# The last batch but one is finished between the last one's steps, and the regions' first rows enter through the matmul of the counts

## The chip, the cores and the metric

The kernel runs on one core of a Trainium2 chip. A core has four compute engines, TensorE (PE), VectorE (DVE), ScalarE (ACT) and GpSimd (POOL), and SyncE (SP), which issues DMAs. Each takes its own instructions in order, and they wait for each other by semaphores. The metric is the time on the device in microseconds, the median of several runs. Smaller is better.

## What is computed

One block of a gated cross-attention model in fp32. Every token of `x` (32 batches of 100 tokens, 256 wide) is normalized and attends with 16 heads of 16 to the 1444 context rows of its batch; the result is projected, normalized, scaled, and added to `x`. Then each token goes through one of 8 experts, the one with the largest router logit, weighted by a softmax over the two largest logits:

```python
x = x + tanh(g_xattn[0]) * xattn(layernorm(x), ctx_2048, mask, ...)   # delta is centred, scaled by 1/sqrt(var+eps), ln_gamma, ln_beta
h = layernorm(x)
logits = einsum('th,eh->te', h, router_w)
top_vals, top_idx = top_k(logits, 2)
expert, weight = top_idx[:, 0], softmax(top_vals)[:, 0]
out = silu(h @ gate_w[e].T) * (h @ up_w[e].T) @ down_w[e].T           # e = expert of the token
x = x + tanh(g_ffn[0]) * weight * out
```

## The kernel before

The work has three stages. First the queries of all 3200 tokens are made. Then a pipeline runs over the 32 batches: batches 0 and 1 are written out, batches 2 to 30 are a loop on each engine (`Fori(2, B - 1)`), batch 31 is written out again (`attend(B - 1, B - 2, B - 3, True)`). Last come the experts, 32 tiles of 128 tokens, each tile with one expert.

A batch has 12 units `u`, three for each of four chunks of its context. For a unit TensorE makes scores (`scores`, L1381), ScalarE takes exponentials (L1214), VectorE clips them (`clip`, L825), and TensorE weighs the values with them (`weigh_values`, L1402); keys and values of the next chunk are projected in between (L1312). The batch before (`p`) and the one before that (`q`) are finished in the same 12 units, a step here and there. The order on every engine is written out by hand. The steps of a finished batch, by their helper and line:

- context: `add_ctx` L831, `turn_ctx` L837, `denominators` L844 to L848, `scale_ctx` L857, `turn_back` L864 on VectorE; `project_ctx` L1428 on TensorE
- `keep_delta` L869, `moments_of_delta` L873 and L876, `centre_delta` L880 on VectorE, `root_of_delta` L626 and L629 on GpSimd
- `first_residual` L890, `moments_of_x1` L895 and L898 on VectorE, `root_of_x1` L633 and L635 on GpSimd, `keep_affine` L903 and L905 on VectorE
- router: `norm_x1` (ScalarE), `transpose_xn` L1411, `keep_xn` L1233 (ScalarE), `logits` L1417
- `keep_logits` L909, `choose_expert` L926 to L934, `second_best` L939 to L941, `exp_gap` (ScalarE), `weigh` L945 to L947
- place: `rank` L1422 and L1423 on TensorE counts, for each token, the tokens of its expert that came before: `tri` times this batch's `choice`, plus `ones_r` times `earlier`, the sum of all `choice` of the batches before. `find_slots` L952 to L957 adds `region_e`, the first row of each expert's region, masks with the choice and sums; `scatter` L649 on GpSimd writes the token's row there by an indirect DMA.

Behind batch 31 these steps of batch 30 (`q`) and of batch 31 (`p`) stand in a row of their own, the tail; then a table of the tiles is made (L1087 to L1100), SyncE loads the sorted rows, and the experts run. `first_residual` of batch 30 also waits for the scatter of batch 29, whose rows it overwrites. `earlier` is cleared (L1048) ahead of batch 0, with `side_set` counting three such memsets; TensorE waits for it in front of its loop, together with the 16 constants that GpSimd makes (`route_consts`).

## Time and profile before

| | |
|---|---|
| median of 3 runs | 1385.83 us (1385.07 to 1385.92) |
| the profiled execution, its own time | 1386.27 us |
| its span in the trace | 1384.5 us |
| TensorE matmuls busy | 1333.1 us, 96% of the span |
| VectorE busy | 1140.3 us, 82% |
| ScalarE busy | 969.2 us, 70% |
| GpSimd busy | 454.1 us, 33% |

Times in the trace count from the span's start. The queries end at about 44 us, the batches at 1277 us, the tail at 1302 us; the rest is the experts. The page gives the busy shares, the chain of work that ended last (each step followed back to what released it), and the costliest groups; the timeline gives single instructions with the idle time in front of them and what ended it. An engine's queue has rows of its own (PEldq for TensorE's). Busy shares of an engine that waits inside a stretch say little of what that stretch costs; for the tail the timeline is read.

### The profile page before, as it was taken

Reading aid. Unit: us, or ns where it says so; the run is one execution under the profiler, and the core shown is the slowest. Engines: PE = TensorE matmul, PEld = TensorE weight load, DVE = VectorE, ACT = ScalarE, POOL = GpSimd, SP = SyncE. Lnnn points to the kernel's source line nnn. Section 1 sums busy time; section 2 is a strip of 40 time slices with the busy share of each in tenths; the row PEclk is TensorE's granted clock in tenths of the full one; section 3 lists DMA queues with packets and bytes.
Section 4 is the critical chain, followed back from the end, with each engine's and each line's share of the span. In section 5 each row is a group of like instructions: output and inputs, shape, how many; then the busy total and the mean of one; then the engine's idle time right before and its main releaser. Section 6 shows DMA issues by size and latency. Waiting matters only on the chain.

```text
span 1384.5 us, 64530 instructions
## 1 busy us (share of the span) xinstructions
PE 1333.1 (96%) x26416; PEld 1207.4 (87%) x26416; DVE 1140.3 (82%) x2373; ACT 969.2 (70%) x1071; POOL 454.1 (33%) x568
## 2 busy tenths in 40 slices
PE   6999999999999999999999999999999999998596
PEld 5899988998988889898899999999999999997496
DVE  6678888888888888888888888888888888886574
ACT  6577777777777777777777777777777777775364
POOL 5423223334343322333333332222233333211255
PEclk9999999999999999999999999999999999999699
DMA  6343221222222222122222222212222222210141
GB/s 192 110 139 103 71 77 43 76 77 69 79 68 77 79 69 71 47 76 79 69 79 67 79 79 69 74 44 78 77 69 79 74 71 79 69 52 6 49 118 61
DMA packets 72610, 105.47 MB, mean 76 GB/s; under 512 B 7462, under 2 KB 52881, under 8 KB 72562
## 3 DMA queue, kind: packets, MB, share of 16 engines
q1 hardware_dynamic: 68834, 98.19, 23.5%
q0 software_dynamic: 3584, 6.62, 1.5%
q8 instruction: 32, 0.52, 0.2%
q14 instruction: 16, 0.13, 0.0%
q10 hardware_dynamic: 144, 0.00, 0.0%
HBM read 64.10 MB, written 41.60 MB: 76 GB/s over the span
## 4 chain that ended last, share of the span: by engine, by line
PE 84%; DVE 6%; ACT 3%; issue 3%; POOL 3%; DMA 1%; POOLq 0%; ACTq 0%; SPq 0%; DVEq 0%
PE ps L1312 41%; PE ps L1381 21%; PE ps L1402 18%; ACT ex L1214 2%; PE ps L1428 2%; POOL out L696 2%; DVE at_p L778 1%; DVE ex L825 1%; DVE kt_p L786 1%; PE ps L1417 1%; DVE cb L831 1%; DVE kt_p L784 1%; PE ps L1411 1%; POOL dest L690 0%; ACT hs L1146 0%
## 5 line engine op out<-in xcount | busy, mean ns | idle before, releaser
L1214 ACT ACTIVATE ex<-ps,m_bias,m_scale 120x1600 f32<-120x1600 f32 (+1 forms) x384 | 648.0, 1688 | 169.3 <-PE ps L1381 164.3
L825 DVE TENSOR_SCALAR ex<-ex 120x1600 f32<-120x1600 f32 (+1 forms) x384 | 388.9, 1013 | 114.7 <-ACT ex L1214 114.7
L1381 PE MATMUL ps<-qbd,kt_p 32*120 32x200 f32 (+1 forms) x9216 | 339.7, 277 | 1.9 <-ACT ex L1214 1.2
L1381 PEld LDWEIGHTS ps<-qbd,kt_p 32*120 32x120 f32 (+1 forms) x9216 | 273.4, 179 | 71.9 <-ACT ex L1214 30.4
L1312 PE MATMUL ps<-wv_p,at_p 128*120 128x256 f32 (+1 forms) x2304 | 322.1, 289 | 1.8 <-DVE kt_p L786 0.3
L1312 PE MATMUL ps<-at_p,wk_p 128*128 128x362 f32 x1536 | 302.9, 340 | 0.0
L1312 PEld LDWEIGHTS ps<-wv_p,at_p 128*120 128x120 f32 (+1 forms) x2304 | 283.9, 182 | 19.7 <-DVE kt_p L786 6.9
L649 POOL DMA_INDIRECT rec_d<-rec,slot_u x32 | 55.4, 1730 | 630.5 <-DVE slot_u L957 317.2
L1312 PEld LDWEIGHTS ps<-at_p,wk_p 128*128 128x128 f32 x1536 | 249.6, 189 | 13.1
L1402 PE MATMUL ps<-ex,v_pair 120*17 120x100 f32 x8192 | 199.7, 249 | 0.0
L1402 PEld LDWEIGHTS ps<-ex,v_pair 120*17 120x17 f32 x8192 | 180.0, 98 | 0.6 <-issue 0.4
L778 DVE TENSOR_TENSOR at_p<-at_raw,at_p 128x722 fp32r<-128x722 f32 x126 | 126.4, 1003 | 1.0 <-ACT at_p L1202 1.0
L1195 ACT COPY v_last<-ps 121x256 f32<-121x256 f32 x128 | 47.9, 374 | 103.1 <-PE ps L1312 103.1
L1187 ACT ACTIVATE kt_p<-ps,bk_sb 128x362 fp32r<-128x362 f32 x128 | 72.0, 563 | 65.9 <-PE ps L1312 65.7
L1402 PE MATMUL ps<-ex,v_last 121*17 121x100 f32 x4096 | 113.4, 251 | 2.1 <-DVE ex L825 2.1
L1202 ACT CAST at_p<-at_raw 128x722 fp32r<-128x722 f32 x126 | 98.8, 784 | 0.0
L807 DVE COPY v_pair<-ps 120x512 f32<-120x512 f32 x128 | 87.3, 682 | 13.9 <-PE ps L1312 12.2
L1402 PEld LDWEIGHTS ps<-ex,v_last 121*17 121x17 f32 x4096 | 83.4, 97 | 15.2 <-DVE ex L825 2.3
L570 POOL TENSOR_TENSOR qst<-qc,head_mask 128x200 fp32r<-128x200 f32 x64 | 73.0, 1140 | 34.4 <-issue 34.4
L786 DVE SCALAR_TENSOR_TENSOR kt_p<-ps,bk_sb,kt_p 128x362 fp32r<-128x362 f32 x128 | 76.2, 595 | 4.5
L784 DVE TENSOR_SCALAR kt_p<-ps,bk_sb 128x362 fp32r<-128x362 f32 x128 | 74.3, 581 | 6.2 <-PE ps L1312 5.9
L792 DVE SCALAR_TENSOR_TENSOR kt_p<-ps,bk_sb,kt_p 128x362 fp32r<-128x362 f32 x128 | 75.0, 586 | 0.5 <-ACT kt_p L1187 0.5
(169 smaller groups left out, 1244.0 us busy)
## 6 DMA issues: line engine op xcount, KB each, us to landing
at_raw<-ctx_t SPq DMA_DIRECT2D x128, 361.0 KB, 3.0
rec_d<-zeros SPq DMA_DIRECT2D x32, 1040.0 KB, 5.7
recs<-rec_d SPq DMA_DIRECT2D x32, 130.0 KB, 2.1
x_all<-x SPq DMA_DIRECT2D x5, 640.0 KB, 7.3
x_in<-x SPq DMA_DIRECT2D x32, 100.0 KB
w_gu<-w_ffn SPq DMA_DIRECT2D x8, 352.0 KB, 3.6
rec_d<-rec,slot_u POOLq DMA_INDIRECT x32, 3.5
out<-y_out,dest POOLq DMA_INDIRECT x32, 2.5
```

The source lines that it names most:

```text
L570: nc.gpsimd.tensor_tensor(hi, wide, head_mask[:], ALU.mult).then_inc(q_masked, 1)
L778: dve.tensor_tensor(at_p[:, s, 1, :, 0:CHUNK], at_raw[:], at_p[:, s, 0, :, 0:CHUNK].bitcast(F32), ALU.subtract).then_inc(at_lo, 1)
L784: dve.tensor_scalar(hi, kps(0), bk_sb[:, 0:1], None, ALU.add).then_inc(k_hi0, 1)
L786: dve.scalar_tensor_tensor(out=lo, in0=kps(0), scalar=bk_sb[:, 0:1], in1=hi.bitcast(F32), op0=ALU.add, op1=ALU.subtract).then_inc(k_ready, 1)
L792: dve.scalar_tensor_tensor(out=lo, in0=kps(1), scalar=bk_sb[:, 1:2], in1=hi.bitcast(F32), op0=ALU.add, op1=ALU.subtract).then_inc(k_ready, 1)
L807: dve.tensor_copy(v_pair[0:n, c % 2, :, :, 0:HD], ps[0:n, 0, 0:2 * D].rearrange("p (t h d) -> p t h d", t=2, h=H)).then_inc(v_pair_ready, 1)
L825: dve.tensor_scalar(e, e, EXP_LO, EXP_HI, ALU.max, ALU.min).then_inc(clipped, 1)
L1202: ac.copy(at_p[:, s, 0, :, 0:CHUNK], at_raw[:]).then_inc(at_hi, 1)
L1214: ac.activation(ex[0:n, u % NE], sps[0:n], ACT.Exp, bias=column(m_bias, n, t, g), scale=column(m_scale, n, t, g)).then_inc(exped, 1)
L1312: last = pe.matmul(dst, lhs(a, k), rhs(b, k), start=q == 0, stop=q == len(todo) - 1)
L1381: last = pe.matmul(sps[0:n, i, m * HR * S:(m + 1) * HR * S], kt_p[rows, x_, c % 2, m, o:o + n], qbd[rows, y, m].rearrange("p h s -> p (h s ...
L1402: last = pe.matmul(ctx_ps(half)[32 * j:32 * j + VW, s * S:(s + 1) * S], vals, ex[0:n, u % NE, i, col:col + S], start=u % HALF == 0 and s = ...
```

## The change

It has two parts. In the tail, `centre_delta` of batch 30 moves ahead of the last clip of batch 31, its `first_residual` and moments ahead of the context of batch 31, its `keep_affine` between `turn_ctx` and `denominators`; its router goes ahead of `project_ctx` of batch 31 on TensorE, its choice ahead of `keep_delta` of batch 31, and its `find_slots` and `weigh` ahead of `first_residual` of batch 31. On GpSimd both tokens' numbers are kept ahead of the root of batch 31's delta.

Then `find_slots` no longer adds `region_e`: row 100 of `earlier` holds it, and `rank` sums over 101 rows. So rows 96 to 127 of `earlier` are copied from `region_e`, and rows 0 to 99 cleared after that. This stands behind batch 1, and the loop waits for `side_set` 4 on TensorE and VectorE.

```diff
-NLINK = 11
+NLINK = 10
...
+            keep_token(B - 2)
+            keep_token(B - 1)
             root_of_delta(B - 1)
-            keep_token(B - 2)
             root_of_x1(B - 1)
             scatter(B - 2)
-            keep_token(B - 1)
             scatter(B - 1)
...
             def find_slots(p, src):
                 dve.wait_ge(ranked, p + 1)
-                dve.tensor_tensor(C, src, region_e[0:S], ALU.add).then_inc(rank_read, 1)
+                dve.tensor_tensor(C, src, PICK, ALU.mult).then_inc(rank_read, 1)
                 dve.wait_ge(rank_read, p + 1)
-                route(p, dve.tensor_tensor(C, C, PICK, ALU.mult))
                 route(p, dve.tensor_reduce(slot_f[0:S], C, AX_X, ALU.add))
...
+                    if last_batch and u == UPB - 1:
+                        centre_delta(p)
                     clip(b * UPB + u, u)
...
-            dve.memset(earlier[:].bitcast(F32), 0.0).then_inc(side_set, 1)
             attend(0, None, None, False)
             attend(1, 0, None, False)
+            dve.wait_ge(route_consts, 16)
+            dve.tensor_copy(earlier[96:P], region_e[96:P]).then_inc(side_set, 1)
             dve.wait_ge(side_set, 3)
-            dve.wait_ge(route_consts, 16)
+            dve.memset(earlier[0:S].bitcast(F32), 0.0).then_inc(side_set, 1)
+            dve.wait_ge(side_set, 4)
             with dve.Fori(2, B - 1) as b:
...
             p, q = B - 1, B - 2
+            first_residual(q)
+            moments_of_x1(q)
             add_ctx(p)
             turn_ctx(p)
+            keep_affine(q)
             denominators(p)
             scale_ctx(p)
             turn_back(p)
-            centre_delta(q)
-            first_residual(q)
-            moments_of_x1(q)
-            keep_delta(p)
-            keep_affine(q)
-            moments_of_delta(p)
-            centre_delta(p)
-            first_residual(p)
-            moments_of_x1(p)
             keep_logits(q, ps[0:S, 5, 0:E])
             choose_expert(q)
             second_best(q)
-            keep_affine(p)
+            keep_delta(p)
+            moments_of_delta(p)
+            centre_delta(p)
             find_slots(q, ps[0:S, 6, 0:E])
             weigh(q)
+            first_residual(p)
+            moments_of_x1(p)
+            keep_affine(p)
             keep_logits(p, ps[0:S, 5, 0:E])
...
-                pe.matmul(dst, ones_r[0:S, 0:S], earlier[0:S], start=False, stop=True).then_inc(ranked, 1)
+                pe.matmul(dst, ones_r[0:S + 1, 0:S], earlier[0:S + 1], start=False, stop=True).then_inc(ranked, 1)
...
-            pe.wait_ge(side_set, 3)
+            pe.wait_ge(side_set, 4)
...
             p, q = B - 1, B - 2
-            project_ctx(p, ps[0:S, 1, SIDE:SIDE + D])
             transpose_xn(q, ps[:, 4, 0:KC * S])
             logits(q, ps[0:S, 5, 0:E])
+            pe.wait_ge(delta_ready, q + 1)
+            project_ctx(p, ps[0:S, 1, SIDE:SIDE + D])
             pe.wait_ge(xts_ready, q + 1)
             rank(q, ps[0:S, 6, 0:E])
```

VectorE at the entry of the loop, difference of before and the change:

```order
 L825 TENSOR_SCALAR ex<-ex 121x1600
-L1053 UNCONDITIONAL_BRANCH
-L1053 ISA
+L1052 CAST earlier<-region_e 32x8
+L1054 MEMSET earlier 100x8
+L1056 UNCONDITIONAL_BRANCH
+L1056 ISA
 L778 TENSOR_TENSOR at_p<-at_raw,at_p 128x2x361
```

A copy and a memset now stand between the last clip of batch 1 and the first operation of the loop.

TensorE in the tail before, from the last weighed values (L1402) on:

```order
186 L1402 MATMUL ps<-ex,v_last 17x100 x16
187 L1428 MATMUL ps<-wo_sb,nt 100x256 x2
188 L1411 MATMUL ps<-ident,xn 128x100 x2
189 L1417 MATMUL ps<-rw_sb,xts 100x8 x2
190 L1422 MATMUL ps<-choice,tri 100x8
```

TensorE at the same place now:

```order
186 L1404 MATMUL ps<-ex,v_last 17x100 x16
187 L1413 MATMUL ps<-ident,xn 128x100 x2
188 L1419 MATMUL ps<-rw_sb,xts 100x8 x2
189 L1430 MATMUL ps<-wo_sb,nt 100x256 x2
190 L1424 MATMUL ps<-choice,tri 100x8
```

The transposes and logits of batch 30 have gone ahead of the projection of batch 31 (L1428, now L1430).

VectorE around the last clip (the L825 with 121 rows) and the last context, difference:

```order
-L825 TENSOR_SCALAR ex<-ex 121x1600
+L880 SCALAR_TENSOR_TENSOR zed<-dlt,mv_d,gam 100x256
+L825 TENSOR_SCALAR ex<-ex 121x1600
+L890 SCALAR_TENSOR_TENSOR rec<-zed,root_d,x_in 100x256
+L895 BN_STATS st_x<-rec 100x6
+L898 BN_AGGR mv_x<-st_x 100x2
 L831 TENSOR_TENSOR cb<-ps,cb 128x4x100
 L837 STREAM_TRANSPOSE ct<-cb 128x512
+L903 SCALAR_TENSOR_TENSOR rec<-mv_x,root_x 100x1
+L905 COPY rec<-root_x 100x1
 L844 TENSOR_SCALAR den<-ct 128x16
```

Six operations of batch 30 now stand before and inside the context's steps of batch 31.

## Rows read from the trace of the kernel before

**Rows 1.** The page: the chain that ended last, share of the span by line.

```profile
PE ps L1312 41%; PE ps L1381 21%; PE ps L1402 18%; ACT ex L1214 2%; PE ps L1428 2%; POOL out L696 2%; DVE at_p L778 1%; DVE ex L825 1%; DVE kt_p L786 1%; PE ps L1417 1%; DVE cb L831 1%; DVE kt_p L784 1%; PE ps L1411 1%; POOL dest L690 0%; ACT hs L1146 0%
```

**Rows 2.** Timeline at the loop's entry: start us, us, engine, line, operation [idle before].

```profile
122.13 1.56 PE L1402 MATMUL ps<-ex,v_pair 120*17 120x100 f32 x64
...
123.35 0.99 DVE L825 TENSOR_SCALAR ex<-ex 121x1600 f32<-121x1600 f32 x1 [0.56 <-ACT ex L1214]
...
123.61 0.89 PE L1381 MATMUL ps<-qbd,kt_p 32*120 32x200 f32 x24
124.27 0.90 DVE L778 TENSOR_TENSOR at_p<-at_raw,at_p 128x722 fp32r<-128x722 f32 x1
```

**Rows 3.** Timeline around the last clip and the last context, same columns.

```profile
1271.73 1.30 POOL L649 DMA_INDIRECT rec_d<-rec,slot_u  x1 [26.00 <-DVE slot_u L957]
...
1274.59 1.31 POOL L629 TENSOR_TENSOR root_d<-wide_d,minus_half 100x1 f32<-100x1 f32 x1
1274.87 0.99 DVE L825 TENSOR_SCALAR ex<-ex 121x1600 f32<-121x1600 f32 x1 [0.88 <-ACT ex L1214]
...
1277.46 0.57 DVE L831 TENSOR_TENSOR cb<-ps,cb 128x400 f32<-128x400 f32 x1 [1.60 <-PE ps L1402]
1278.07 0.71 DVE L837 STREAM_TRANSPOSE ct<-cb 128x512 f32<-128x512 f32 x1
```

**Rows 4.** Timeline of the tail behind it, same columns.

```profile
1280.64 2.00 PE L1428 MATMUL ps<-wo_sb,nt 128*100 128x256 f32 x4 [3.23 <-DVE nt L864]
...
1283.06 0.16 DVE L903 SCALAR_TENSOR_TENSOR rec<-mv_x,root_x 100x1 f32<-100x1 f32 x1
...
1284.98 0.84 PE L1417 MATMUL ps<-rw_sb,xts 128*100 128x8 f32 x4 [0.42 <-ACT xts L1233]
...
1285.35 0.49 DVE L890 SCALAR_TENSOR_TENSOR rec<-zed,root_d,x_in 100x256 f32<-100x256 f32 x1 [0.93 <-POOL root_d L629]
...
1286.40 0.18 DVE L898 BATCH_NORM_AGGREGATE mv_x<-st_x 100x2 f32<-100x6 f32 x1
...
1286.94 0.59 POOL L635 TENSOR_TENSOR root_x<-wide_x,minus_half 100x1 f32<-100x1 f32 x1
...
1288.21 0.15 DVE L903 SCALAR_TENSOR_TENSOR rec<-mv_x,root_x 100x1 f32<-100x1 f32 x1
...
1288.36 0.17 DVE L952 TENSOR_TENSOR r_b<-ps,region_e 100x8 f32<-100x8 f32 x1
...
1289.40 0.21 DVE L947 TENSOR_SCALAR rec<-r_m,tg 100x1 f32<-100x1 f32 x1
...
1291.06 0.17 DVE L909 COPY lg<-ps 100x8 f32<-100x8 f32 x1 [1.45 <-PE ps L1417]
...
1292.80 0.16 DVE L941 TENSOR_TENSOR r_m<-r_m 100x1 f32<-100x1 f32 x1
...
1293.99 0.21 DVE L947 TENSOR_SCALAR rec<-r_m,tg 100x1 f32<-100x1 f32 x1
```

**Rows 5.** Line L1495, TensorE's queue, loop entry: count, duration ns, first to last start.

```profile
L1495 PEldq MOVE  x1: 33/33/33, 123.1 to 123.1; - x1
L1495 PEldq FUSED_REGOPS  x1: 41/41/41, 123.2 to 123.2; - x1
```

**Rows 6.** Timeline of VectorE in the loop, behind `find_slots`.

```profile
1233.98 0.69 DVE L807 COPY v_pair<-ps 120x512 f32<-120x512 f32 x1 [0.21 <-PE ps L1312]
```

**Rows 7.** The page: DMA issues of the scatter, count, median us to landing.

```profile
rec_d<-rec,slot_u POOLq DMA_INDIRECT x32, 3.5
```

**Rows 8.** Windows: length; busy of PE, PEld, DVE, ACT, POOL; PEclk; DMA.

```profile
40.40:43.70 3.30, 3.30 (x14) 3.30 (x14) 1.46 (x3) 0.79 (x1) 3.24 (x9) 0.50 0.40 112
```

**Rows 9.** Timeline of TensorE: two like groups early, and the 0.80 gap.

```profile
33.34 3.75 PE L1312 MATMUL ps<-hst_p,wq_p 128*128 128x320 f32 x24 [0.33 <-ACT qc L1159]
39.10 5.32 PE L1312 MATMUL ps<-hst_p,wq_p 128*128 128x320 f32 x24 [2.01 <-DVE hst_p L731]
...
1269.18 0.88 PE L1381 MATMUL ps<-qbd,kt_p 32*120 32x200 f32 x24 [0.80 <-ACT ex L1214]
```

## The prediction

> **What bounds the kernel now.** I read first the chain that ended last: its shares go to TensorE's matmuls of keys and values, scores and weighed values, L1312, L1381 and L1402 with 80% [rows 1]. So nearly the whole span is TensorE going through 32 batches, and a microsecond there is a microsecond of the result. Only in two places does the change touch what TensorE waits for: the entry of the loop over batches 2 to 30, and the tail behind the last batch. Then I read the timeline of both. At the entry [rows 2] the reader is to see that TensorE has no gap: its weighed values of batch 1 end at 122.13 + 1.56 = 123.69, and the first scores of batch 2 start at 123.61, while VectorE is still in its last clip of batch 1, 123.35 to 124.34. TensorE owes this to running ahead of VectorE. In the tail [rows 3, 4] everything is one thread through all engines: the last weighed values, the turned context of batch 31, the projection L1428, moments, two roots on GpSimd, the router, the counts, to the last weight at 1293.99 + 0.21 = 1294.20. Work of batch 30 lies between those steps, partly in them.
>
> The profiled execution took 1386.27 us around a span of 1384.5; the median of the three runs is 1385.83. I sum differences and add them to the median.
>
> **The new wait at the loop's entry.** `earlier` used to be cleared at the start, long before anybody asked. Now VectorE writes it behind batch 1: a copy of 32 rows, a wait for it, a memset of 100 rows, and TensorE waits for `side_set` 4, that is for this memset, ahead of its loop. VectorE takes its instructions in order, so the copy stands behind the clip and starts at about 124.28 (in the rows an independent instruction starts 0.08 ahead of the end of such a clip: 124.27 against 124.34 [rows 2]). The trace has no such copy; small VectorE operations on 100 rows take 0.15 to 0.21 [rows 4], the seven from L952 to L947 take 1289.40 + 0.21 - 1288.36 = 1.25, so 0.18 each with the wait between. Two of them: memset over at 124.28 + 0.36 = 124.64. On TensorE's queue the loop's entry then still has to be gone through: its first register move is at 123.1 and its block of register operations at 123.2 [rows 5], the first scores at 123.61 [rows 2], so up to 0.5 from move to matmul. A part of that is the wait for the exponentials, so I take 0.4. The scores of batch 2 start at 124.64 + 0.4 = 125.04 in place of 123.61: **+1.4 us**. The bounds: 1.0, if the queue needs no more than a hop of 0.05 behind the memset, and 1.6, with 0.5 and a slow copy.
>
> Is it given back? Behind the wait on TensorE stands the whole loop, and ScalarE and VectorE wait for its scores in turn. TensorE had no idle time here that the delay could fill. VectorE's own loop entry moves by less (its next operation, L778 at 124.27, by about 0.6), so it isn't late for TensorE's keys. I take nothing back.
>
> A rule that would price this otherwise: the Trainium skill, "Runtime: NRT & Kernel Launch", section "Instruction fetch mechanics", says that a taken branch to code outside the sequencer's small window waits for a fetch of that code, and now that branch stands on the path. The trace speaks against a price here: move and register block, on the two sides of the branch, are about 0.1 apart [rows 5]. No term is taken from it.
>
> **One operation less in each batch.** `find_slots` loses the addition of the regions' first rows, which a row more in the matmul of the counts now brings. That matmul streams the same 8 columns; I cost it at nothing, since what grows is only the number of rows it sums over. In the loop VectorE saves some 0.2 per batch, but directly behind `find_slots` it waits 0.21 for TensorE before it copies the values (L807 [rows 6]): the saving becomes waiting. 29 times nothing. Only in the tail is it on the path: -0.18, once, for batch 31.
>
> **The tail, step by step** (batch 30 is the last but one, 31 the last).
>
> 1. Before the last clip VectorE now centres batch 30 (0.49, as the like operation L890 [rows 4]). It was idle 0.88 ahead of that clip [rows 3], so the clip at 1274.87 isn't touched.
> 2. Then `first_residual` and moments of batch 30. They wait for the root (1274.59 + 1.31 = 1275.90), for the clip's end (1275.86), and for the scatter of batch 29, issued at 1271.73 [rows 3] with 3.5 to landing in the median [rows 7]: about 1275.2. All three are met at 1275.95; the three operations take 1286.40 + 0.18 - 1285.35 = 1.23 [rows 4], so till 1277.2. The context's sum starts at 1277.46 [rows 3]. Hidden, with 0.25 to spare. If the root is held by the clip and comes 0.4 later, 0.2 of it is late.
> 3. `keep_affine` of batch 30 comes between the turning of the context (till 1278.78 [rows 3]) and the denominators: two small operations, L903 and L905, not waited for by it. Its root on GpSimd needs 0.95 from the end of the moments (1286.58 to 1287.53 [rows 4]): 1278.15, in time. The denominators start some 0.08 later: **+0.08**. If the root isn't there, because VectorE's larger operations hold GpSimd (1.31 for the root beside the clip [rows 3], 0.59 for L635 [rows 4]), the cost is up to 0.6.
> 4. From `keep_affine` to the end of the logits of one batch (xn, transposes, xts, L1417) it was 1284.98 + 0.84 - 1283.06 = 2.76 [rows 4]. So the logits of batch 30 end at 1278.74 + 2.76 = 1281.5. The context would let the projection start at 1280.64 + 0.08, but TensorE takes its queue in order and now has the logits ahead of it: the projection (2.00) runs 1281.45 to 1283.45, where it ended at 1282.64. **+0.8** for what follows.
> 5. VectorE chooses the expert of batch 30 meanwhile: L909 to L941 was 1.90 for batch 31, 1.8 without the counting: 1281.53 to 1283.3, just in time for `keep_delta` at 1283.49.
> 6. From the projection's end to `first_residual` it was 1285.35 - 1282.64 = 2.71, in which VectorE also did `keep_affine` of batch 30 (L903 at 1283.06, some 0.14), now gone: 1283.45 + 2.57 = 1286.0. Inside the wait for the root go `find_slots` and `weigh` of batch 30, six operations, 1.07, behind the centring that ends at about 1285.15: till 1286.1. So `first_residual` of batch 31 is at 1286.1 in place of 1285.35: +0.75.
> 7. Moments till 1287.3, root 0.95 later, `keep_affine` at 1288.3. Before, the root was there at 1287.53, but VectorE was still choosing for batch 30 and came to L903 at 1288.21. So **+0.1** is what is left at this point: the 0.65 that the old order lost here is just what the projection has lost.
> 8. From there on the thread is the same, but for the operation less: 0.1 - 0.18 = **-0.1** at the last weight. The scatters, the table and the experts follow unchanged; scatter 30 waits on GpSimd behind the root of batch 31 and starts still over 4 us ahead of scatter 31.
>
> **Sum:** +1.4 - 0.1 = +1.3, so 1385.83 + 1.3 = 1387.1 us.
>
> **The rivals.**
>
> - *The entry costs nothing* (0.10). For it: TensorE might find slack later in batch 2. Against it: no idle time there. 1385.83 - 0.1 = 1385.7.
> - *The clock falls at the entry* (0.14), the case on the other side, slower beyond what can be told. TensorE's idle time at the entry grows to 125.04 - 123.69 = 1.35. After an idle time of 2.01 the trace shows a stretch from 40.4 to 43.7 at a granted clock of 0.50, so 1.2 GHz, and the 24 matmuls there took 5.32 where they had taken 3.75; an idle time of 0.80, at 1269, left it as it was [rows 8, 9]. 1.35 lies between. If it falls, 1.57 more: 1387.1 + 1.6 = 1388.7. It decides from an idle time that no row places. The Trainium skill, "TensorE: Matmul & The Clock Gate", section "Part 1: The HAM clock gate", says that the reduced clock is the default and sustained activity lifts it; by that the short wait can fall on either side. The trace agrees with the two levels.
> - *The tail gains after all* (0.10): the logits of batch 30 are through before the context is ready, and step 4 costs nothing. Then VectorE, with the choice of batch 30 till 1283.3, sets `keep_delta`, and not more than 0.2 of the 0.8 comes back: 1386.9. A gain of 1 us or more in the tail would need the steps behind `keep_affine` of batch 31 to be shorter, which the change doesn't touch. I keep 1385.2 as this case's far end together with a small entry.
> - *The tail loses* (0.12): steps 2 and 3 both late, 0.2 + 0.6: 1387.1 + 0.8 = 1387.9.
> - *The loop gains* (0.04): if the operation less did shorten 29 batches by 0.1 to 0.18 each, 3 to 5 us: 1383. The wait in [rows 6] speaks against it.
>
> **How the numbers follow.** The forecast as summed has 0.50, within 1386.4 to 1387.8. The range from 1385.2 to 1388.8 takes in the entry without cost, both ends of the tail and the fallen clock, and leaves out the gaining loop and a fallen clock together with a losing tail. Told from no change is what differs by over 0.2%, 2.8 us, so below 1383.1 or above 1388.6. Faster: 0.04, the loop's case. Slower: somewhat over half of the fallen clock's 0.14, since 1388.7 lies just beyond the bound, and 0.05 for what no row shows, together 0.13. Same: 0.83.
>
> **What would show it.** At the entry: TensorE idle 1.0 to 1.6 ahead of its first scores of batch 2, released by VectorE, and the granted clock in the 5 us behind. In the batches that follow: the same period. In the tail: logits of batch 30 ahead of the projection, whose end lies some 6.0 behind the start of the context's sum instead of 5.2; `keep_affine` of batch 31 with at most 0.2 change against the same zero; and one operation less in the end. I'm wrong if the first scores of batch 2 start without a gap, if a batch in the loop has another length, or if the tail from the last weighed values to the last weight differs by more than 0.8.

## The result, and the profile after

| | before | changed |
|---|---|---|
| median, us (11 runs each, on one chip) | 1385.83 | 1388.86 |
| lowest to highest | 1385.00 to 1386.78 | 1387.34 to 1389.73 |
| ratio, 95% interval | | 1.0018 [1.0011, 1.0026] |
| profiled execution, span | 1386.27, 1384.5 | 1388.83, 1387.1 |

The change costs 2.5 us by the ratio, 3.0 by the medians, where +1.3 was forecast. The changed median lies just beyond the range's upper end of 1388.8; by the ratio it would be 1388.3, inside it. The interval is clear of 1, and the difference is around the 0.2% from which one can be told.

The page's chain by line is that of [rows 1] in new line numbers:

```profile
PE ps L1314 42%; PE ps L1383 21%; PE ps L1404 17%; ACT ex L1216 2%; PE ps L1430 2%; POOL out L696 2%; DVE at_p L778 1%; DVE ex L825 1%; DVE kt_p L786 1%; PE ps L1419 1%; DVE cb L831 1%; DVE kt_p L784 1%; PE ps L1413 1%; PE ps L1326 0%; POOL dest L690 0%
```

So TensorE still bounds the whole, and the loss is to be looked for where it stood still. All comparisons below count time from one zero, the start of the last scores of batch 1 (119.58 after, 120.61 before).

**The loop's entry**, timeline of the changed kernel (start us, us, engine, line, operation [idle before]), against [rows 2]:

```profile
119.58 0.89 PE L1383 MATMUL ps<-qbd,kt_p 32*121 32x200 f32 x24
...
121.09 1.56 PE L1404 MATMUL ps<-ex,v_pair 120*17 120x100 f32 x64
...
122.32 0.99 DVE L825 TENSOR_SCALAR ex<-ex 121x1600 f32<-121x1600 f32 x1 [0.56 <-ACT ex L1216]
123.35 0.17 DVE L1052 CAST earlier<-region_e 32x8 fp32r<-32x8 f32 x1
123.58 0.07 DVE L1054 MEMSET earlier<- 100x8 f32 x1
...
124.08 0.88 PE L1383 MATMUL ps<-qbd,kt_p 32*120 32x200 f32 x24 [1.43 <-DVE earlier L1054]
124.23 0.91 DVE L778 TENSOR_TENSOR at_p<-at_raw,at_p 128x722 fp32r<-128x722 f32 x1 [0.58 <-DVE earlier L1054]
```

The wait is there as forecast: TensorE starts its scores 0.43 behind the memset's end at 123.65. From the zero they come at 4.50 where it was 3.00, so +1.50. VectorE's own first operation of the loop, L778, is 4.65 behind the zero instead of 3.66: 0.99 later, not 0.6. It too goes through its loop entry only behind the memset, which takes 0.58 till L778 starts; before, L778 started 0.07 ahead of the clip's end, so this entry lay beside the clip's 0.99.

**Batch 2.** VectorE's clip and GpSimd's second step of a weight split (the pieces of the expert weights that are split into two parts in the loop) after:

```profile
136.86 1.29 POOL L616 TENSOR_TENSOR w_da<-w_da 128x512 fp32r<-128x512 f32 x1
137.28 1.72 DVE L825 TENSOR_SCALAR ex<-ex 120x1600 f32<-120x1600 f32 x1
...
139.56 0.39 PE L1413 MATMUL ps<-ident,xn 100*128 100x100 f32 x2 [0.46 <-DVE kt_p L792]
```

and the same two operations before:

```profile
136.61 1.04 DVE L825 TENSOR_SCALAR ex<-ex 120x1600 f32<-120x1600 f32 x1
136.88 1.91 POOL L616 TENSOR_TENSOR w_da<-w_da 128x512 fp32r<-128x512 f32 x1
```

Before, the clip started 0.27 ahead and GpSimd's operation was drawn out, which nobody waited for. Now it starts 0.42 behind, ends at 139.00, that is 0.85 behind the end of GpSimd's operation (138.15), and the keys that follow it make TensorE wait. What turned the order is that the two moved by different amounts: counted from the zero GpSimd's operation comes 1.01 later than before, the clip 1.70. The difference to before, from the zero, grows from 1.50 to 2.29 within this batch. From there the loop keeps its period: 2.23 at the end of batch 30.

**The last batch** (unit 10 is the last but one of its 12), timeline after, against [rows 3]:

```profile
1272.74 1.10 POOL L649 DMA_INDIRECT rec_d<-rec,slot_u  x1 [25.81 <-DVE slot_u L956]
1273.12 1.56 DVE L825 TENSOR_SCALAR ex<-ex 120x1600 f32<-120x1600 f32 x1 [1.30 <-ACT ex L1216]
...
1273.87 1.39 POOL L621 TENSOR_TENSOR x_in<-x_in,bet 100x256 f32<-100x256 f32 x1
...
1275.94 1.46 POOL L626 TENSOR_SCALAR wide_d<-mv_d,rsc,eps_ln 100x1 f32<-100x1 f32 x1 [0.68 <-DVE mv_d L876]
1276.20 0.99 DVE L825 TENSOR_SCALAR ex<-ex 121x1600 f32<-121x1600 f32 x1
1277.24 1.16 PEld L1404 LDWEIGHTS ps<-ex,v_last 121*17 121x17 f32 x32 [1.85 <-DVE ex L825]
1277.24 1.54 PE L1404 MATMUL ps<-ex,v_last 121*17 121x100 f32 x32 [1.62 <-DVE ex L825]
1277.48 0.57 POOL L629 TENSOR_TENSOR root_d<-wide_d,minus_half 100x1 f32<-100x1 f32 x1
1278.15 0.48 DVE L890 SCALAR_TENSOR_TENSOR rec<-zed,root_d,x_in 100x256 f32<-100x256 f32 x1 [0.96 <-issue]
...
1279.30 0.57 DVE L831 TENSOR_TENSOR cb<-ps,cb 128x400 f32<-128x400 f32 x1
```

The scatter stands 0.38 ahead of the clip of unit 10, not 0.18, since `find_slots` is an operation shorter, and now the clip is drawn out, 1.56 for 0.99, as is the addition of beta (`add_beta`, L621) behind the scatter, 1.39 for 0.73. What follows moves: `keep_delta` and the two small operations behind it, and the first step of the root, L626, which now meets the last clip and takes 1.46. The last clip itself starts 0.13 later than the loop's delay accounts for, since `centre_delta` of batch 30 ends only at its start. The root is there at 1278.05, 0.86 behind the last clip's end; `first_residual` and the moments behind it end only at 1279.3, and the context's sum, whose matmuls are through at 1278.78, waits for VectorE: +0.51 on the path.

**The tail**, against [rows 4]:

```profile
1283.17 2.01 PE L1430 MATMUL ps<-wo_sb,nt 128*100 128x256 f32 x4
...
1287.85 0.48 DVE L890 SCALAR_TENSOR_TENSOR rec<-zed,root_d,x_in 100x256 f32<-100x256 f32 x1
...
1290.01 0.16 DVE L903 SCALAR_TENSOR_TENSOR rec<-mv_x,root_x 100x1 f32<-100x1 f32 x1 [0.93 <-POOL root_x L635]
...
1295.59 0.21 DVE L947 TENSOR_SCALAR rec<-r_m,tg 100x1 f32<-100x1 f32 x1
```

The projection loses another 0.69, `keep_affine` of batch 31 gets 0.73 of it back, the missing operation 0.20.

**The experts.** Windows of the changed kernel in their first tiles (length; busy of PE, PEld, DVE, ACT, POOL; PEclk; DMA):

```profile
1306.00:1308.00 2.00, 2.00 (x10) 1.93 (x9) 0.43 (x1) 1.94 (x3) 0.00 (x0) 0.50 0.14 47
...
1310.00:1312.00 2.00, 2.00 (x13) 1.99 (x12) 1.18 (x3) 1.60 (x5) 0.00 (x0) 0.75 0.00 0
```

and of the kernel before:

```profile
1306.00:1308.00 2.00, 2.00 (x12) 1.74 (x11) 0.68 (x2) 1.99 (x6) 0.00 (x0) 0.82 0.00 0
```

Both are at 1.2 GHz when the experts begin. The clock is back at about 1306.7 before and 1311.0 after, that is 5.3 and 8.0 behind the first normalized tile (1301.42, 1303.02), and from this tile to the first output tile it takes 8.87 before and 9.90 after: +1.03. In this execution as much is given back near the start, where the stretch at a granted clock of 0.50 [rows 8] is missing; of the changed kernel, against [rows 9]:

```profile
39.61 3.78 PE L1314 MATMUL ps<-hst_p,wq_p 128*128 128x320 f32 x24 [1.99 <-DVE hst_p L731]
```

The same 24 matmuls behind the same wait took 5.32 before. So the two spans differ by 2.6, though the difference from the zero to the last store is 3.6.

### The profile page after: what moved, and what is told of

Read it like the earlier page. It is cut to its first block, busy times and chain, and to the rows that moved or that the text cites. A ratio compares the mean times of both kernels' runs of the same rounds, so it can differ in the third digit from the quotient of the medians.

```text
span 1387.1 us, 64470 instructions
## 1 busy us (share of the span) xinstructions
PE 1332.8 (96%) x26416; PEld 1207.5 (87%) x26416; DVE 1137.3 (82%) x2342; ACT 969.6 (70%) x1071; POOL 437.0 (32%) x568
## 4 chain that ended last, share of the span: by engine, by line
PE 84%; DVE 6%; issue 3%; ACT 3%; POOL 2%; DMA 1%; POOLq 0%; ACTq 0%; SPq 0%; DVEq 0%
PE ps L1314 42%; PE ps L1383 21%; PE ps L1404 17%; ACT ex L1216 2%; PE ps L1430 2%; POOL out L696 2%; DVE at_p L778 1%; DVE ex L825 1%; DVE kt_p L786 1%; PE ps L1419 1%; DVE cb L831 1%; DVE kt_p L784 1%; PE ps L1413 1%; PE ps L1326 0%; POOL dest L690 0%
## 5 line engine op out<-in xcount | busy, mean ns | idle before, releaser
L825 DVE TENSOR_SCALAR ex<-ex 120x1600 f32<-120x1600 f32 (+1 forms) x384 | 390.7, 1017 | 114.4 <-ACT ex L1216 114.4
L649 POOL DMA_INDIRECT rec_d<-rec,slot_u x32 | 38.2, 1195 | 625.8 <-DVE slot_u L956 314.0
L778 DVE TENSOR_TENSOR at_p<-at_raw,at_p 128x722 fp32r<-128x722 f32 x126 | 126.4, 1003 | 1.6 <-ACT at_p L1204 1.0
```

The costliest lines, as they stand in the source:

```text
L778: dve.tensor_tensor(at_p[:, s, 1, :, 0:CHUNK], at_raw[:], at_p[:, s, 0, :, 0:CHUNK].bitcast(F32), ALU.subtract).then_inc(at_lo, 1)
L825: dve.tensor_scalar(e, e, EXP_LO, EXP_HI, ALU.max, ALU.min).then_inc(clipped, 1)
```

## The experiments

Three theories run through this part: A, the setting of `earlier` behind batch 1 costs its wait at the entry and a collision of VectorE and GpSimd in batch 2; B, the order of the tail costs; C, the shorter `find_slots` shifts GpSimd's work of batch 31 into the clips. The recorded expectations letter their theories anew for each run, so an "A" there need not be the A here. The kernel before was timed again beside each group of runs: 1386.41 for late_init, early_init, tail_only and counts_only, 1385.87 for pe_wait_3, late_init_split, pool_init and beta_first, 1386.27 for pe_wait_2 and mid_project. Every ratio below is to it.

The table is read from one profile of each: start of the event from the zero, minus the same in the kernel before. `end b2` and `end b30` are VectorE's placing of the next queries (L799) behind these batches, `ctx sum` is L831, `first output` the first L1130. The clock's phases show in it: `ctx sum` is up to 0.6 early where the clock was still high for the last weighed values (0.88 for the group, against 1.50), and the step from the last weight to the first output tile holds the phase at the experts.

| kernel | scores b2 | end b2 | end b30 | ctx sum | projection | affine 31 | last weight | first output |
|---|---|---|---|---|---|---|---|---|
| the change | 1.50 | 2.29 | 2.23 | 2.87 | 3.56 | 2.83 | 2.63 | 3.66 |
| late_init | 1.51 | 2.31 | 2.26 | 1.66 | 1.66 | 1.69 | 1.70 | 2.45 |
| early_init | 0.00 | 0.08 | 0.04 | 0.68 | 1.38 | 0.65 | 0.46 | 0.45 |
| tail_only | 0.00 | 0.07 | -0.04 | -0.02 | 0.68 | 0.08 | 0.10 | 0.10 |
| counts_only | 0.00 | 0.27 | 0.28 | -0.26 | -0.26 | -0.26 | -0.45 | 0.73 |
| pe_wait_3 | 1.38 | 2.17 | 2.00 | 2.63 | 3.33 | 2.59 | 2.40 | 2.44 |
| late_init_split | 1.50 | 1.60 | 3.30 | 2.70 | 2.70 | 2.73 | 2.73 | 3.95 |
| pool_init | 0.00 | 0.01 | -0.23 | 0.40 | 1.10 | 0.36 | 0.17 | 0.96 |
| beta_first | 0.00 | 0.05 | -0.07 | -0.39 | 0.30 | -0.43 | -0.62 | 0.58 |
| pe_wait_2 | 0.01 | 1.09 | 1.16 | 1.80 | 2.49 | 1.77 | 1.59 | 1.70 |
| mid_project | 0.01 | 0.04 | -0.03 | -0.34 | -0.33 | -0.93 | -1.12 | -1.09 |

**late_init**: the kernel before, with only the setting of `earlier` moved.

```diff
-            dve.memset(earlier[:].bitcast(F32), 0.0).then_inc(side_set, 1)
             attend(0, None, None, False)
             attend(1, 0, None, False)
+            dve.wait_ge(route_consts, 16)
+            dve.tensor_copy(earlier[96:P], region_e[96:P]).then_inc(side_set, 1)
             dve.wait_ge(side_set, 3)
-            dve.wait_ge(route_consts, 16)
+            dve.memset(earlier[0:S].bitcast(F32), 0.0).then_inc(side_set, 1)
+            dve.wait_ge(side_set, 4)
...
-            pe.wait_ge(side_set, 3)
+            pe.wait_ge(side_set, 4)
```

> Before, with one edit: the copy and the memset of `earlier` stand behind batch 1 and TensorE's loop waits for them; the counts and the tail are as before. Theory A (the entry costs): TensorE idles 1.4 ahead of its first scores of batch 2, as in the trace of the change, and batch 2 loses another 0.7 because a clip of VectorE meets GpSimd's splitting of weights; the last weighed values come 2.1 later than before counted from the scores of batch 1, and the time is 1388.0 (+2.1). Theory B (the tail costs, the entry is small): below 1386.6. Theory C (the entry's wait costs only itself, the loss in batch 2 belongs to the changed find_slots): +1.4, 1387.2.

Measured: 1388.19 against 1386.41, ratio 1.0012 [1.0003, 1.0021]. Entry and batch 2 are those of the change to 0.02, so both losses belong to this edit alone. Its last weight is only 1.70 late because here the clock was still high for the last weighed values.

**early_init**: the change, with its copy and memset ahead of batch 0 instead.

```diff
-            attend(0, None, None, False)
-            attend(1, 0, None, False)
             dve.wait_ge(route_consts, 16)
             dve.tensor_copy(earlier[96:P], region_e[96:P]).then_inc(side_set, 1)
             dve.wait_ge(side_set, 3)
             dve.memset(earlier[0:S].bitcast(F32), 0.0).then_inc(side_set, 1)
+            attend(0, None, None, False)
+            attend(1, 0, None, False)
             dve.wait_ge(side_set, 4)
+            dve.wait_ge(route_consts, 16)
```

> The change, with the copy and the memset put where the old memset was, ahead of batch 0, where VectorE is idle. Theory A: no idle time at the loop's entry and none more in batch 2; what stays is the tail, +0.4 against before: 1386.2. Theory B (the tail costs): still 1387.5 or more. Theory C, for which the shorter find_slots shifts VectorE against GpSimd in the loop: +0.7 and more stay in batch 2, 1387.

Measured: 1387.62, ratio 1.0008 [0.9999, 1.0017]. By the time alone this is where theory B was expected, not A; but in the trace entry and batch 2 cost nothing more, and the copy is paid elsewhere. Timeline in batch 0:

```profile
47.58 3.52 POOL L607 MEMSET w_db<- 128x4096 f32 x1
...
48.32 2.81 DVE L1050 CAST earlier<-region_e 32x8 fp32r<-32x8 f32 x1
...
51.20 0.07 DVE L1052 MEMSET earlier<- 100x8 f32 x1
...
53.39 2.44 PE L1315 MATMUL ps<-wv_p,at_p 128*120 128x256 f32 x18 [1.44 <-DVE kt_p L786]
```

A copy of 8 columns, 0.17 at the entry, took 2.81 and ended with GpSimd's memset (51.13, 51.10); the keys were late and TensorE idle 1.44. This lies ahead of the table's zero and isn't in it; from the end of batch 30 to the last weight the table has +0.42, against +0.40 in the change.

**tail_only**: the kernel before with the new order of the tail, nothing else; against the change:

```diff
-                dve.tensor_tensor(C, src, PICK, ALU.mult).then_inc(rank_read, 1)
+                dve.tensor_tensor(C, src, region_e[0:S], ALU.add).then_inc(rank_read, 1)
                 dve.wait_ge(rank_read, p + 1)
+                route(p, dve.tensor_tensor(C, C, PICK, ALU.mult))
...
-            pe.wait_ge(side_set, 4)
+            pe.wait_ge(side_set, 3)
```

> Before, with only the tail in its new order; find_slots, the counts and the first memset as before. Theory A: the addition of beta to batch 30 starts behind a scatter that comes as late as before, so it doesn't meet the clip; first_residual of batch 30 fits ahead of the context's sum, and the last weight comes within 0.2 of before: 1385.9. Theory B: the reordering itself costs 0.5 or more between the last weighed values and the last weight: 1386.4 and more.

Measured: 1386.35, ratio 0.9999 [0.9990, 1.0008]. The projection is 0.68 late, `keep_affine` of batch 31 0.08, the last weight 0.10: theory B by itself costs 0.1, as the sum had it.

**counts_only**: the kernel before with the row in the counts, the shorter `find_slots`, `earlier` set ahead of batch 0, and the old tail; of the edit, the matmul:

```diff
-                pe.matmul(dst, ones_r[0:S, 0:S], earlier[0:S], start=False, stop=True).then_inc(ranked, 1)
+                pe.matmul(dst, ones_r[0:S + 1, 0:S], earlier[0:S + 1], start=False, stop=True).then_inc(ranked, 1)
```

> Before, with only the regions' rows in row 100 of `earlier` (set ahead of batch 0) and one operation less in find_slots; the tail in its old order. Theory A: the loop keeps its period; in the last batch the scatter of batch 29 ends 0.4 earlier, the addition of beta behind it meets the clip of unit 10, which takes 1.5 in place of 1.0, and TensorE idles 0.5 ahead of its values of that unit; the last weight 0 to 0.2 earlier than before by the saved operation: 1385.8 to 1386.0. Theory B: -0.2 and no longer clip: 1385.6.

Measured: 1386.72, ratio 1.0001 [0.9992, 1.0010]. The clip of unit 10 takes 1.55, so theory C's shift comes with the shorter `find_slots`. With the old tail it costs almost nothing: the last weighed values start 0.05 later from the end of batch 30, and nobody there waits for the root of batch 30 before the context's sum. The +0.27 in batch 2 arises in one group of 24 scores that took 1.33 where it had taken 1.06, at a granted clock of 1.00 in both; early_init, which sets `earlier` at the same place, has 0.08, and the cause is open.

The same copy in batch 0 shows how much its place decides:

```profile
46.92 3.52 POOL L607 MEMSET w_db<- 128x4096 f32 x1
49.21 1.26 DVE L1048 CAST earlier<-region_e 32x8 fp32r<-32x8 f32 x1
```

Here it began later beside GpSimd's memset, ended again 0.03 behind it, and TensorE had no idle time by it.

**pe_wait_3**: the change, with another wait on TensorE.

```diff
-            pe.wait_ge(side_set, 4)
+            pe.wait_ge(side_set, 3)
```

> The change with one number different: TensorE waits for side_set 3 ahead of its loop, not 4. VectorE still copies and clears behind batch 1; the choice of batch 0, for which TensorE waits later, comes behind that. Theory A (TensorE's wait behind VectorE's clip is the 1.50): the gap ahead of the first scores of batch 2 is gone, under 0.2, and the time falls by 1.5 against the change, and by up to 0.8 more if the collision in batch 2 hangs on that shift: 1386.6 to 1387.4 against 1388.9. Theory B (VectorE's own later start holds TensorE all the same, by its keys): a gap of 0.5 or more moves to the keys or values of batch 2, and less than 1.0 is saved.

Measured: 1388.57, ratio 1.0021 [1.0012, 1.0030], not the 1386.6 to 1387.4 expected. The expectation was for a wait taken away, and this one wasn't: `side_set` 3 is now the copy. It ended at 123.51, and the scores followed at 123.95, 0.44 behind, as they follow the memset by 0.43. So it confirms only that the release and TensorE's loop entry take 0.43 together, and the question went to pe_wait_2.

**late_init_split**: late_init, with GpSimd's second split of batch 2 behind its scatter instead of ahead of it.

```diff
-                split_piece(b - 1)
+                if b != 2:
+                    split_piece(b - 1)
                 scatter(b - 2)
                 add_beta(b - 1)
+                if b == 2:
+                    split_piece(b - 1)
```

> late_init (before, with the copy and memset behind batch 1), with GpSimd's splitting of the second piece of weights moved behind the scatter of batch 0, so out of the stretch in which VectorE's clip of unit 3 of batch 2 took 1.7. Theory A (the 0.79 in batch 2 is VectorE held by GpSimd's operation with two SBUF inputs): the clip takes 1.0 to 1.1 and the first query placing behind batch 2 is at +1.5 against before, not +2.3. Rival (the 0.79 comes from the shift itself, by queues or DMAs): still +2.2 or more. Time 1387.4 by theory A, 1388.2 by the rival.

Measured: 1390.47 (6 runs), ratio 1.0032 [1.0020, 1.0044], worse, yet batch 2 shows what was asked: with no split beside it, it adds 0.10 instead of 0.80. The moved split does the same damage one batch on:

```profile
163.90 1.94 POOL L616 TENSOR_TENSOR w_da<-w_da 128x512 fp32r<-128x512 f32 x1
164.62 1.99 DVE L781 TENSOR_TENSOR at_p<-at_raw,at_p 128x722 fp32r<-128x722 f32 x1
...
169.57 2.44 PE L1317 MATMUL ps<-wv_p,at_p 128*120 128x256 f32 x18 [1.61 <-DVE kt_p L789]
```

L781 took 1.99 where 0.91 is usual, and ended 0.77 behind GpSimd's operation; the root queued behind the split was late too; TensorE idle 1.61.

**pool_init**: the change, with `earlier` set by GpSimd at the end of its constants.

```diff
+                pool.wait_ge(route_consts, 16)
+                nc.gpsimd.tensor_copy(earlier[96:P], region_e[96:P]).then_inc(route_consts, 1)
+                pool.wait_ge(route_consts, 17)
+                nc.gpsimd.memset(earlier[0:S].bitcast(F32), 0.0).then_inc(route_consts, 1)
...
-            dve.wait_ge(route_consts, 16)
-            dve.tensor_copy(earlier[96:P], region_e[96:P]).then_inc(side_set, 1)
-            dve.wait_ge(side_set, 3)
-            dve.memset(earlier[0:S].bitcast(F32), 0.0).then_inc(side_set, 1)
-            dve.wait_ge(side_set, 4)
+            dve.wait_ge(side_set, 2)
+            dve.wait_ge(route_consts, 18)
...
-            pe.wait_ge(side_set, 4)
-            pe.wait_ge(route_consts, 16)
+            pe.wait_ge(side_set, 2)
+            pe.wait_ge(route_consts, 18)
```

> The change, with the copy and the memset of `earlier` made by GpSimd at the end of its constants, at about 44 us. Theory A: no wait at the loop's entry, none more in batch 2, and VectorE isn't held in batch 0, where early_init's copy of 32x8 took 2.8 beside GpSimd's large memset. What stays is the tail, whose scatter of batch 29 ends earlier and whose addition of beta then meets the clip: +0.4 to +0.5 at the last weight, so 1386.9 against 1386.4 of before. Rival (early_init's +1.2 has another cause): 1387.6 again.

Measured: 1386.82, ratio 1.0005 [0.9996, 1.0014]. The two operations take 0.19 and 0.10 at 44.05, and entry and batch 2 cost nothing. What the shift costs is left: +0.6 from the end of batch 30 to the context's sum.

**beta_first**: pool_init, with `add_beta` of batch 30 ahead of the scatter of batch 29.

```diff
-            scatter(B - 3)
             add_beta(B - 2)
+            scatter(B - 3)
```

> pool_init, with GpSimd adding beta to batch 30's rows ahead of the scatter of batch 29, not behind it. Theory A: the clip of unit 10 of the last batch takes 1.0, not 1.56; the context's sum of batch 31 isn't late, and the last weight is at -0.1 against before, as the prediction summed for the tail. Rival (the tail in its new order loses by itself where find_slots is shorter): the last weight at +0.3 or more. Time 1386.3 by theory A.

Measured: 1385.48, ratio 0.9998 [0.9989, 1.0007]. Timeline in batch 31:

```profile
1271.60 1.50 POOL L653 DMA_INDIRECT rec_d<-rec,slot_u  x1 [25.11 <-DVE slot_u L960]
1271.98 0.99 DVE L829 TENSOR_SCALAR ex<-ex 120x1600 f32<-120x1600 f32 x1 [1.30 <-ACT ex L1217]
```

The scatter stands 0.38 ahead of the clip as in the change, but now it is the one drawn out, and the clip has its 0.99. From the end of batch 30 to the context's sum pool_init loses 0.63; here nothing is lost, and 0.32 is gained by a clock that fell later than in the kernel before (0.88 for the last weighed values). pool_init had the same 0.88, so between the two only the order differs. That the order of two instructions on GpSimd takes the loss away confirms theory C.

**pe_wait_2**: the change, with TensorE waiting for nothing of the late setting.

```diff
-            pe.wait_ge(side_set, 4)
+            pe.wait_ge(side_set, 2)
```

> The change, but TensorE waits only for the two settings that stand ahead of batch 0 (side_set 2); VectorE still copies and clears `earlier` behind batch 1. With the wait for 3, TensorE still waited for the copy: it ended at 123.51 and the scores came at 123.95, 0.44 behind; with the wait for 4 the memset ended at 123.65 and they came at 124.08, 0.43 behind. Theory A (all of the 1.50 at the entry is TensorE's wait, and the 0.79 in batch 2 comes from the later clips): the first scores of batch 2 start where they did before the change (+0.0 to +0.1), no gap; VectorE is 0.6 late at its loop entry only, and batch 2 costs 0 to 0.3; what is left is the tail of the change, +0.4, with up to 1 us from the experts' clock phase: 1386.3 to 1387.1. Rival (VectorE's lateness alone makes TensorE late for its keys): +0.6 at the second scores of batch 2 and the collision in part: 1387.5 or more.

Measured: 1387.07, ratio 1.0009 [1.0000, 1.0018]. The time is in the range given for theory A, but the trace takes the rival's side at the entry:

```profile
122.67 0.88 PE L1383 MATMUL ps<-qbd,kt_p 32*120 32x200 f32 x24
...
124.31 0.91 DVE L778 TENSOR_TENSOR at_p<-at_raw,at_p 128x722 fp32r<-128x722 f32 x1 [0.58 <-DVE earlier L1054]
...
127.43 2.44 PE L1314 MATMUL ps<-wv_p,at_p 128*120 128x256 f32 x18 [0.85 <-DVE kt_p L786]
```

The first scores have no gap, but VectorE, 0.99 late, is late for TensorE's keys, and TensorE has lost 1.01 by the scores that close the batch's first chunk, 1.09 by its end. So the copy and memset cost about 1.0 by VectorE's queue alone; TensorE's wait lies over it and makes 1.5. And the collision is absent here:

```profile
136.65 1.05 DVE L825 TENSOR_SCALAR ex<-ex 120x1600 f32<-120x1600 f32 x1
136.94 1.92 POOL L616 TENSOR_TENSOR w_da<-w_da 128x512 fp32r<-128x512 f32 x1
```

From the zero the clip moved by 0.99 and GpSimd's operation by 1.01, so the clip is still first, by 0.29. In the change TensorE's own wait moved the clip before it by 1.49, that one was drawn out (1.41 for 1.19), and the clip in question came 1.70 later, GpSimd's operation again 1.01. So the 0.5 us that TensorE loses more in the change decides who is first.

**mid_project**: beta_first, with the projection between the transposes and the logits of batch 30.

```diff
             transpose_xn(q, ps[:, 4, 0:KC * S])
-            logits(q, ps[0:S, 5, 0:E])
             pe.wait_ge(delta_ready, q + 1)
             project_ctx(p, ps[0:S, 1, SIDE:SIDE + D])
+            logits(q, ps[0:S, 5, 0:E])
...
             turn_back(p)
-            keep_logits(q, ps[0:S, 5, 0:E])
-            choose_expert(q)
-            second_best(q)
             keep_delta(p)
             moments_of_delta(p)
             centre_delta(p)
-            find_slots(q, ps[0:S, 6, 0:E])
-            weigh(q)
+            keep_logits(q, ps[0:S, 5, 0:E])
+            choose_expert(q)
             first_residual(p)
             moments_of_x1(p)
+            second_best(q)
             keep_affine(p)
+            find_slots(q, ps[0:S, 6, 0:E])
+            weigh(q)
```

> beta_first with another order in the tail: TensorE transposes batch 30, then projects the context of batch 31, then forms the logits of batch 30; VectorE keeps, sums and centres delta of batch 31 first, takes logits and choice of batch 30 inside the wait for the root of delta, and second_best inside the wait for the root of x1. In beta_first the turned context was ready at 1280.26 and the projection began at 1281.09 behind the logits, so it comes 0.8 earlier; keep_affine of batch 31 comes at about 1287.2 instead of 1287.93, and the last weight 0.7 earlier: 1.3 ahead of the kernel before, measured from the scores of batch 1. Time: 1385.5 - 0.7 = 1384.8, if the experts' clock phase takes nothing of it; up to 1 us of it is lost if the clock stays low longer. Rival (the order of the tail is worth nothing, since the choice of batch 30 now delays first_residual of batch 31): keep_affine at 1287.9, 1385.5.

Measured: 1384.85 against 1386.27, ratio 0.9988 [0.9979, 0.9997], the one version that is faster than both kernels. Its interval is clear of 1, but 0.12% is less than the 0.2% from which a difference is told.

```profile
1280.56 2.00 PE L1431 MATMUL ps<-wo_sb,nt 128*100 128x256 f32 x4 [0.42 <-DVE nt L868]
...
1282.35 0.72 PE L1420 MATMUL ps<-rw_sb,xts 128*100 128x8 f32 x4
...
1287.54 0.16 DVE L907 SCALAR_TENSOR_TENSOR rec<-mv_x,root_x 100x1 f32<-100x1 f32 x1 [0.49 <-POOL root_x L639]
```

The projection no longer waits for the logits; the last weight comes 0.50 earlier than in beta_first, not 0.7, since `first_residual` waits some 0.2 behind the choice of batch 30.

## Why the prediction was right or wrong

The time came out near the upper end of the range, and that is luck: this end stood there for a clock that falls at the entry (+1.6), which it did not. What carried the time there were two other things, a collision in batch 2 (0.79) and a late root in the last batch (0.13 and 0.51). The forecast had the first nowhere and of the second 0.2, in a rival.

- **Entry, wait** (+1.4): right. Measured 1.50, with 0.43 from the memset's end to the scores where 0.4 was taken.
- **"I take nothing back"; VectorE "isn't late for TensorE's keys"**, and in what would show it **"the same period"**: here the prediction failed, by one of its own signs of being wrong (a batch in the loop has another length). It asked only whether the delay is given back, not what a delay does to engines that hadn't waited. Batch 2 costs another 0.79 (late_init 0.80; without the split there 0.10). VectorE's delay was sized at 0.6; the two operations took 0.30 (123.35 to 123.65), but its own loop entry of 0.58 came out from under the clip as well, 0.99 in all, and this by itself costs TensorE 1.0 (pe_wait_2), which in the change is hidden beneath the larger wait. Behind batch 2 the period is that of before.
- **The operation less per batch** (nothing in the loop, -0.18 once): right, -0.20, and no batch of the loop is shorter.
- **Tail, step 1** (the clip "isn't touched"): so in tail_only, where VectorE is idle 0.36 ahead of it. With the drawn-out clip of unit 10 in front, the centring ends at the last clip's start and costs 0.13 (0.12 to 0.13 in the four runs like it: early_init, pe_wait_3, pool_init and pe_wait_2).
- **Tail, step 2** ("hidden, with 0.25 to spare. If the root is held by the clip ... 0.2 of it is late"): the mechanism is named there, but not what starts it. The clip at unit 10 was drawn out and L626 held, so the root came 3.2 later from the zero than in [rows 3], where the loop had brought 2.2: 0.51 on the path at the sum. tail_only has neither, so the step holds as long as `find_slots` has its old length; the sum priced the two edits apart, and they cost together what neither costs alone.
- **Steps 3 to 8** (+0.08, +0.8, +0.1, -0.1 in the end): right in tail_only, where the projection is +0.68, `keep_affine` +0.08 and the last weight +0.10 with the old `find_slots`; in the change 0.69 is lost and 0.93 comes back behind it.
- **The sum at the last weight**: forecast +1.3; measured 1.50 + 0.79 - 0.06 + 0.13 + 0.51 + 0.69 - 0.73 - 0.20 = +2.63. The measured ratio is this much. The clock's phase at the experts, up to 1.2 in single runs, was not in the sum; it goes either way.
- **Rivals.** The entry without cost and the gaining loop are out. The clock did not fall at the entry: the granted clock is 1.00 in all four windows from 122 to 130, after an idle time of 1.43. The rival's reading of [rows 9] was wrong as well: after the change an idle time of 1.99 at the same place had no slow group behind it (3.78), while in late_init and counts_only the same 1.99 had one (5.32), so the length of an idle time doesn't by itself decide. The losing tail came true in its first half (step 2, 0.5 to 0.6 instead of 0.2); step 3 was in time.

## What to carry to other kernels

An instruction put where a loop is entered costs every engine in whose queue it stands its own time and the walk through the loop entry that used to lie under other work; put such settings where the engine has slack, and look at what runs beside them there. When engines contend for something, a delay of half a microsecond can decide which of two operations is drawn out: list for each large operation on VectorE what GpSimd does at that time, and how far apart they start, before pricing a shift at its own size. And in a tail that is one thread, slide the other batch's work into the waits on both sides of the longest step rather than ahead of it.

## What the runs showed of the hardware

- **VectorE and GpSimd draw each other out, and beside GpSimd's large operations the one that starts first keeps its time.** Clip first by 0.27: 1.04 and 1.91 for GpSimd's operation. Clip second by 0.42: 1.72 and 1.29. A copy of 32 x 8 started 0.74 behind a memset of GpSimd that ran 3.52: 2.81, and started 2.29 behind it in counts_only: 1.26; both ended 0.03 behind the memset. VectorE memsets of 0.15 and 0.07, at 48.11 and 48.21 beside the same memset of early_init, were not held. The Trainium skill, "SBUF — State Buffer", section "SBUF: two separate sides", calls this an exclusive lock on a shared pair of ports, between a GpSimd operation and a VectorE operation in a two-port mode or with two inputs in SBUF, kept by the one that starts first for its whole instruction while the other is fully blocked. The trace agrees nearly: the drawn-out clip and L781 end 0.85 and 0.77 behind GpSimd's operation, a little less than they take by themselves, 0.98 and 0.91; the copy, 0.17 by itself, ends only 0.03 behind.
- **That rule does not explain the scatter.** With 0.38 between scatter and clip, the clip is drawn out (1.56, the scatter 1.10) where `add_beta` stands behind the scatter on GpSimd, and the scatter (1.50, the clip 0.99) where it doesn't. With 0.18 between them, in the kernel before, the scatter took 1.30 and the clip 0.99. Why stays open; no run takes it apart.
- **Where the clock comes back at the experts differs between runs of nearly the same work.** It came back 5.3 behind the first normalized tile before and 8.0 behind it after, and from this tile to the first output tile it took 8.87 and 9.90. It does not simply follow the arrival: in counts_only the first tile came at 1300.91, earlier than before, and the clock at about 1309.1, 8.2 behind it, 9.99 to the output. Over the profiles of this case it cost up to 1.2 us, nearly the whole forecast, so a difference of 1 us between two single executions can be the clock alone. What sets it was not tried.
